# Row statistics of a second layer norm taken from VectorE to ScalarE

## Chip, core and metric

One core of a Trainium2 chip runs the whole program in one launch. The metric is the device time in microseconds (us), the median of several runs. The engines are TensorE (PE in the profile, its weight loads PEld), VectorE (DVE), ScalarE (ACT), GpSimd (POOL) and SyncE (SP, which only issues DMA transfers here).

## What is computed

Images of 3 x 224 x 224 are cut into patches of 16 x 16 and projected to 192 channels; the patches are ordered along a Hilbert curve (256 per image) and 77 text tokens are put behind them, 333 tokens for each of 32 images. Then come two residual steps, each on a layer norm of its input without gain or bias:

```
h = concat(patches(x), txt)
h = h + attention(layernorm(h))
h = h + experts(layernorm(h))
def layernorm(x, eps=1e-5): return (x - mean(x)) / sqrt(var(x) + eps)
```

The attention is a dynamic convolution: a depthwise convolution over 9 neighbours and small products give scores, a softmax over the 9 taps gives weights, and these weight a window of 9 projected values. The expert step sends each token to the best 2 of 8 experts (192 to 2 x 512 to 192, with silu) and adds the weighted results back.

## The kernel before

The program has two blocks. The first, the token stage, handles the images in 16 pairs; its later part works on 8 groups (NG) of 4 images. The second block, the expert stage, walks a list of tiles of gathered tokens; it holds no layer norm.

**A pair p (two images).** TensorE projects the patches (`patch`, L1157); DVE writes them with their bias to a row buffer (`patches_out`, L733), beside the text that SP loads. ACT makes the mean and the variance of each row in two passes with an accumulator (`moments`: L528 for the scaled minus mean, L535 for the mean of squares), six rows a partition; GpSimd turns them into a scale and a shift (`layer_norm`, L421 to L427, called by `pair_norm`); ACT applies them (`normalise`, L554). TensorE transposes (L1169), ACT copies the transposes out (`tiles_out`, L565 and L566) and DVE makes the low halves (`low_tiles`, L752). TensorE does the convolution (`conv`, L1183), the values (`values`, L1196 and L1201) and the scores (L1215); DVE combines (`attend`, L743); ACT copies values and scores to the row buffer (`values_out`, L574; `scores_out`, L584 and L586). SP stores the rows to DRAM.

**A group g (four images, two pairs).** A partition holds 11 rows (R) of a group: its scores `kb`, a window of values `vx` and the hidden rows `hg`. DVE does the softmax (L772 to L786, with ACT's L623 in between) and then, per slice of rows, nine products (`tap`, L792) and nine sums (L810) into `hg` (`window`). There are two slices, rows 0 to 5 and 6 to 10. After each slice `slice_stats` (L824) takes the statistics of the second layer norm from `hg`: one `bn_stats` (L827) and one `bn_aggr` (L834) a row. The first `bn_stats` raises `window_done`, the last `bn_aggr` raises `aggr2_done`. GpSimd's `slice_norm` waits for `aggr2_done` and makes scale and shift; ACT's `normalise_slice` (L596) applies them into `xn`; `high_parts` (L607) makes fp16 copies, GpSimd's `low_parts` (L444, L445) their rests. TensorE transposes `xn` in six steps and multiplies with the gate's weights (`logits`, `route`: L1231, L1245, L1247), with ACT's copies (`routing_out`, L617) in between; DVE chooses the best two (`top_two`) and each token's slot (`offsets`, `places`); GpSimd scatters the rows to the experts' slots by indirect DMA (L139).

**Order.** Each engine's program is written out by hand for 8 iterations `it`, each with the pairs p = 2 it and p + 1, the softmax of group it - 1, the routing of group it - 2 and the scatters of group it - 3; what is left of the last groups follows behind the loop (the tail). An engine does its instructions in order. DVE's windows are a generator of which `part(n)` takes n steps between the other work; `slice_stats` is one such step. ACT's order in an iteration: values and moments of p + 1, `normalise_slice` of the first slice of group it - 2, the scores of p, `values_out(p + 1, 0)`, then the first three `routing_out` copies with four steps of `moments(p + 2)` behind each, `normalise_slice` of the second slice, the other copies, and so on. GpSimd ends an iteration with `slice_norm` of the first slice of group it - 1, and has `slice_norm` of the second slice of group it - 2 between two parts of the scatters. SP's window loads and stores of hidden rows wait for `window_done`.

The iteration's end on TensorE is `counts_before` (L1256, L1257). The routing interleaves with the convolution: the copies that L1245 waits for gate the next convolution steps.

Of the kernel before, what the change touches and what calls it, by code (L numbers as in the profile page):

```python
# [9 lines left out]
TI, TT, D = CURVE * CURVE, 77, 192  # L10
# [51 lines left out]
def build(nc, x, txt, wpatch, tokb, dw, pw, pwb, akA, akB, akb, ptA, ptB, ptb, wg, wgpair, W1, W2,  # L62
# [14 lines left out]
    def settled(eng):  # L77

        eng.sem_inc(passed, 1)

    top = ExitStack()
    with top:
# [63 lines left out]
        with st:  # L146
# [47 lines left out]
            mv2 = sb("mean_var2", [128, R, 2])  # L194
            rs2 = sb("rstd2", [128, 2, R])
            tmp2 = sb("tmp2", [128, 2, R])


            xTr = [sb(f"xTr{n}", [128, 3 * 128]) for n in range(2)]
# [63 lines left out]
            sum_out = sem("sum_out")  # L263
            window_done = sem("window_done")
            aggr2_done = sem("aggr2_done")
            xn_ready, xh_ready, xl_ready = sem("xn_ready"), sem("xh_ready"), sem("xl_ready")
            tr_ready, tr_evac, lg_ready, lg_read = sem("tr_ready"), sem("tr_evac"), sem("lg_ready"), sem("lg_read")
            routed = sem("routed")
# [26 lines left out]
            def last(p):  # L295
                return p == NPAIR - 1
# [111 lines left out]
            def _(pool):  # L408
# [25 lines left out]
                def slice_norm(g, s):  # L434
                    ss, n = slice(*SLICES[s]), NSL * g + s
                    pool.wait_ge(aggr2_done, n + 1)
                    wait(pool, xn_ready, n + 1 - NSL)
                    layer_norm(mv2[:, ss, 0], mv2[:, ss, 1], tmp2[:, :, ss], rs2[:, :, ss], SLICES[s][1] - SLICES[s][0],
                               ln2_step, NLN * n)

                def low_parts(g, s):
                    ss, x16 = slice(*SLICES[s]), xrow16[g % 2]
# [52 lines left out]
            def _(act):  # L495
# [20 lines left out]
                def moments(p):  # L516

                    u = p % 2
                    act.wait_ge(h_in_rows, 2 * p + 2)
                    act.wait_ge(txt_loaded[u], 16 * (p // 2 + 1))  # L520
                    wait(act, ln_step, NLN * p)
                    wait(act, tq_ready, 3 * p - 3)
                    settled(act)

                    def spare(n):
                        return qn[u][:, n // 2, n % 2 * D:(n % 2 + 1) * D]
                    for n in range(6):
                        ins = nc.scalar.activation(spare(n), rowb[u][:, n // 2, n % 2, D:2 * D], ACT.Identity,  # L528
                                                   scale=-1 / (D * ROOT), accum_out=mean[:, n:n + 1])
                        if n == 5:  # L530
                            ins.then_inc(mean_done, 1)
                        yield
                    act.wait_ge(mean_done, p + 1)
                    for n in range(6):
                        ins = nc.scalar.activation(spare(n), rowb[u][:, n // 2, n % 2, D:2 * D], ACT.Square,  # L535
                                                   bias=mean[:, n:n + 1], scale=1 / ROOT, accum_out=var[:, n:n + 1])
                        if n == 5:
                            ins.then_inc(var_done, 1)
                        yield
# [37 lines left out]
                def scores_out(p):  # L577
                    u = p % 2
                    for c in range(3):
                        act.wait_ge(kern_ready, 3 * p + c + 1)  # L580
                        if c == 0:
                            wait(act, row_stored[u], 64 * (p // 2))
                        T = CT[c]
                        nc.scalar.mul(rowb[u][0:T, c, :, 2 * D:2 * D + HA * K],  # L584
                                      bankN[0:T, 0:2 * HA * K].rearrange("p (m k) -> p m k", m=2), 1 / CSCALE)
                        nc.scalar.mul(rowb[u][0:T, c, :, 2 * D + HA * K:ROW],  # L586
                                      bankN[0:T, 2 * HA * K:2 * H * K].rearrange("p (m k) -> p m k", m=2), 1 / CSCALE)\
                          .then_inc(kern_evac, 1)

                def normalise_slice(g, s):  # L590
                    n = NSL * g + s
                    act.wait_ge(ln2_step, NLN * (n + 1))
                    wait(act, xl_ready, n + 1 - NSL)
                    wait(act, tr_ready, NQ * g)
                    for r in range(*SLICES[s]):
                        ins = nc.scalar.activation(xn[:, r, :], hg[g % 2][:, r, :], ACT.Identity,  # L596
                                                   bias=rs2[:, 1, r:r + 1], scale=rs2[:, 0, r:r + 1])
                    ins.then_inc(xn_ready, 1)

                def high_parts(g, s):  # L600
                    act.wait_ge(xn_ready, NSL * g + s + 1)
                    if s == 0:
                        wait(act, rows_sent, g - 1)
                        if g == 1:
                            act.wait_ge(fill_done, 16 * NFILL)
                    ss = slice(*SLICES[s])
                    nc.scalar.copy(xrow16[g % 2][:, ss, 0:D], xn[:, ss, :]).then_inc(xh_ready, 1)  # L607
# [13 lines left out]
                def exponentials(g):  # L621
                    act.wait_ge(sc_ready, g + 1)
                    nc.scalar.activation(kb[g % 2][:, :, :], kb[g % 2][:, :, :], ACT.Exp).then_inc(sc_exp, 1)  # L623
# [7 lines left out]
                tiles_out(0)  # L631
                for it in range(NG):
                    p = 2 * it
                    second = moments(p + 1)
                    if it:
                        values_out(p, 0)
                    for _ in range(6):
                        next(second)
                    if it:
                        values_out(p, 1)  # L640
                    all_of(second)
                    if it > 1:
                        normalise_slice(it - 2, 0)
                    if it == 0:
                        normalise(1)
                        values_out(0, 0)
                        values_out(0, 1)
                    values_out(p, 2)
                    if it > 1:
                        high_parts(it - 2, 0)  # L650
                    if it:
                        normalise(p + 1)
                    if it == 1:
                        act.wait_ge(empty_set, 2)
                        fill(0)
                    if it == 2:
                        fill(2)
                    if it:
                        exponentials(it - 1)
                    tiles_out(p + 1)  # L660
                    scores_out(p)
                    following = iter(()) if last(p + 1) else moments(p + 2)
                    values_out(p + 1, 0)
                    if it > 1:
                        routing_out(it - 2, 0, AFTER, following)
                        values_out(p + 1, 1)
                        normalise_slice(it - 2, 1)
                        routing_out(it - 2, AFTER, NQ, following)
                    else:
                        for _ in range(6):  # L670
                            next(following, None)
                        values_out(p + 1, 1)
                        all_of(following)
                    values_out(p + 1, 2)
                    if not last(p + 1):
                        normalise(p + 2)
                    if it == 1:
                        fill(1)
                    if not last(p + 1):
                        tiles_out(p + 2)  # L680
                    if it > 1:
                        gate_exponential(it - 2)
                    scores_out(p + 1)
                    if it > 1:
                        high_parts(it - 2, 1)
                normalise_slice(NG - 2, 0)
                high_parts(NG - 2, 0)
                routing_out(NG - 2, 0, AFTER)
                exponentials(NG - 1)
                normalise_slice(NG - 2, 1)  # L690
                routing_out(NG - 2, AFTER, NQ)
                high_parts(NG - 2, 1)
# [23 lines left out]
            def _(dve):  # L716
# [105 lines left out]
                    yield  # L822

                def slice_stats(g, s):  # L824
                    settled(dve)
                    for r in range(*SLICES[s]):
                        ins = V.bn_stats(stats2[:, r, :], hg[g % 2][:, r, :])  # L827
                        if r == SLICES[s][0]:
                            ins.then_inc(window_done, 1)
                    a = done(ins)  # L830
                    after(a)
                    settled(dve)
                    for r in range(*SLICES[s]):
                        ins = V.bn_aggr(mv2[:, r, :], stats2[:, r, :])  # L834
                    ins.then_inc(aggr2_done, 1)
# [813 lines left out]
```

## Time and profile before

| | us |
|---|---|
| median of 3 runs | 1398.11 |
| lowest, highest | 1396.71, 1400.33 |
| profiled execution, span from first to last instruction | 1437.1 |
| busy in it: PE, DVE, ACT, POOL | 1152.1, 990.7, 571.0, 672.5 |

The profile is of one execution, whose span is all that the page tells of its time; the runs were timed apart from it. Busy time is that of instructions on the engine; an idle stretch is named by what ended it, with an arrow. A row of the timeline merges like instructions that follow each other (xN). The granted clock of TensorE is given as a share: 1.00 is 2.4 GHz, 0.5 is 1.2 GHz. "Issue" is a wait that the profile puts to nothing that it shows.

### The profile page before, as it was taken

Reading aid. Unit: us, or ns where it says so; the run is one execution under the profiler, and the core shown is the slowest. Engines: PE = TensorE matmul, PEld = TensorE weight load, DVE = VectorE, ACT = ScalarE, POOL = GpSimd, SP = SyncE. Lnnn points to the kernel's source line nnn. Section 1 sums busy time; section 2 is a strip of 40 time slices with the busy share of each in tenths; the row PEclk is TensorE's granted clock in tenths of the full one; section 3 lists DMA queues with packets and bytes.
Section 4 is the critical chain, followed back from the end, with each engine's and each line's share of the span. In section 5 each row is a group of like instructions: output and inputs, shape, how many; then the busy total and the mean of one; then the engine's idle time right before and its main releaser. Section 6 shows DMA issues by size and latency. Waiting matters only on the chain. (4 is left out here: it accounts for less than half of the span.)

```text
span 1437.1 us, 32220 instructions
## 1 busy us (share of the span) xinstructions
PE 1152.1 (80%) x9280; PEld 959.0 (67%) x9281; DVE 990.7 (69%) x2207; ACT 571.0 (40%) x1685; POOL 672.5 (47%) x534
## 2 busy tenths in 40 slices
PE   5898796886779698675363089999999999999995
PEld 4676575665557576554233068888888888888995
DVE  5117938996979969699997367666666666666663
ACT  2433354544425354252124045444444444444442
POOL 1000220663655546375677626455545455454554
PEclk9899797997979889785685589999999999999998
DMA  9069994655626555454912174544444444444442
GB/s 312 7 171 323 329 320 136 177 162 130 187 91 187 132 153 133 108 141 123 308 45 65 54 138 57 64 63 51 61 64 53 61 63 56 59 59 58 65 63 29
DMA packets 210933, 174.42 MB, mean 121 GB/s; under 512 B 118233, under 2 KB 194439, under 8 KB 210849
## 3 DMA queue, kind: packets, MB, share of 16 engines
q1 hardware_dynamic: 166592, 114.66, 32.6%
q0 software_dynamic: 34000, 33.80, 14.4%
q10 hardware_dynamic: 10256, 24.88, 4.7%
q8 instruction: 47, 0.77, 0.2%
q14 instruction: 38, 0.30, 0.1%
HBM read 69.39 MB, written 87.89 MB: 109 GB/s over the span
## 5 line engine op out<-in xcount | busy, mean ns | idle before, releaser
L1421 POOL DMA_INDIRECT out<-yb,meta x175 | 287.6, 1644 | 302.0 <-DMA out<-yb,meta 173.7
L139 POOL DMA_INDIRECT expert_inputs<-slot_rows,slots x176 | 223.1, 1268 | 68.5 <-issue 59.1
L1448 ACT ACTIVATE silu<-bankG 128x256 f32<-128x256 f32 (+1 forms) x368 | 137.1, 373 | 295.6 <-PE bankG L1530 292.6
L1490 DVE TENSOR_TENSOR hidden<-silu,bankU 128x256 f32<-128x256 f32 (+1 forms) x368 | 150.0, 408 | 132.6 <-PE bankU L1530 84.0
L1183 PE MATMUL bankK<-normedT,conv_w 128*128 128x333 f16 x1296 | 229.9, 337 | 10.9 <-DVE normedT L752 5.6
L1183 PEld LDWEIGHTS bankK<-normedT,conv_w 128*128 128x128 f16 x1296 | 139.1, 110 | 82.5 <-DVE normedT L752 6.6
L810 DVE TENSOR_TENSOR hidden_group<-hidden_group,prod 128x960 f32<-128x960 f32 (+1 forms) x135 | 175.4, 1299 | 0.5
L792 DVE TENSOR_TENSOR prod<-window_values,kb 128x960 f32<-128x960 f32 (+1 forms) x135 | 173.4, 1291 | 3.4
L1543 PE MATMUL bankY<-expert_weights,hidden_high 128*128 x700 | 172.4, 246 | 0.9
L1544 PE MATMUL bankY<-expert_weights,hidden_high 128*128 x700 | 172.7, 247 | 0.0
L1545 PE MATMUL bankY<-expert_weights,hidden_low 128*128 x700 | 172.2, 246 | 0.0
L1444 ACT CAST hidden_high<-hidden 128x256 f16<-128x256 f32 (+1 forms) x368 | 142.9, 388 | 52.0 <-DVE hidden L1490 50.0
L1484 DVE TENSOR_TENSOR hidden_low<-hidden,hidden_high 128x256 f16<-128x256 f32 (+1 forms) x368 | 150.3, 408 | 13.4 <-ACT hidden_high L1444 1.5
L1526 PE MATMUL bankG<-xeT,expert_weights 128*128 128x256 f16 (+1 forms) x368 | 99.1, 269 | 59.4 <-DMA xeT<-expert_inputs 50.2
L421 POOL TENSOR_TENSOR tmp<-variance,pool_constants 128x6 f32<-128x6 f32 x16 | 8.4, 524 | 279.7 <-ACT normed L535 279.7
L1157 PE MATMUL bankH<-wp_sb,patches 128*128 128x192 f32 x768 | 129.6, 330 | 10.4 <-DMA tokb_sb<-in_tokb 10.4
L1157 PEld LDWEIGHTS bankH<-wp_sb,patches 128*128 128x128 f32 x768 | 127.4, 193 | 10.1 <-DMA tokb_sb<-in_tokb 10.1
L1465 DVE TENSOR_SCALAR yb<-bankY,slot_weight 128x192 f32<-128x192 f32 x175 | 65.3, 413 | 65.8 <-PE bankY L1545 65.8
L1526 PE MATMUL bankU<-xeT,expert_weights 128*128 128x256 f16 (+1 forms) x368 | 99.1, 269 | 0.1
L1529 PE MATMUL bankG<-xeT,expert_weights 128*128 128x256 f16 (+1 forms) x368 | 98.8, 269 | 0.0
L1528 PE MATMUL bankG<-xeT,expert_weights 128*128 128x256 f16 (+1 forms) x368 | 98.8, 268 | 0.0
L1530 PE MATMUL bankG<-xeT,expert_weights 128*128 128x256 f16 (+1 forms) x368 | 98.7, 268 | 0.0
(202 smaller groups left out, 2445.2 us busy)
## 6 DMA issues: line engine op xcount, KB each, us to landing
patches<-in_x SPq DMA_DIRECT2D x16, 1536.0 KB, 9.0
expert_inputs<-slot_rows ACTq DMA_DIRECT2D x6, 3430.0 KB, 20.1
token_rows<-rowbuf SPq DMA_DIRECT2D x32, 492.0 KB
window_values<-token_rows SPq DMA_DIRECT2D x32, 264.0 KB
hidden_group<-token_rows SPq DMA_DIRECT2D x32, 264.0 KB
window_values<-token_rows SPq DMA_DIRECT2D x32, 192.0 KB
kb<-token_rows SPq DMA_DIRECT2D x32, 148.5 KB
token_rows<-rowbuf SPq DMA_DIRECT2D x32, 148.0 KB
```

The costliest lines, as they stand in the source:

```text
L139: nc.gpsimd.indirect_dma_start(out=xslots[:, :], out_offset=bass.IndirectOffsetOnAxis(ap=idx[g % 2][:, k, r:r + 1], axis=0), in_=xrow[g % ...
L792: return V.tensor_tensor(to[:, 0:(hi - lo) * D].rearrange("p (a d) -> p a d", d=IPG), vx[g % 2][:, (lo + k) * D:(hi + k) * D].rearrange("p ...
L810: added[k] = done(V.tensor_tensor(acc, acc, prod[k % 2][:, 0:(hi - lo) * D], ALU.add))
L1157: mm = T_.matmul(bankH[c][:, m * D:(m + 1) * D], xb[u][:, m, kc * TI + c * 128:kc * TI + c * 128 + 128], wp_sb[:, kc, :], start=(kc == 0), ...
L1183: mm = T_.matmul(bankK[(u + t) % 2][:, 0:L], conv_w[:, t // 2, part_, k, :], qT[u][:, half, t, k:k + L], start=(n == 0), stop=(n == 3 * K ...
L1421: nc.gpsimd.indirect_dma_start(out=out[:, :], out_offset=bass.IndirectOffsetOnAxis(ap=to, axis=0), in_=yb[v][:, c, :] if real else yb[v][0 ...
L1484: V.tensor_tensor(hl[v][:, j, 0:s], hf[j % 2][:, 0:s], hh[v][:, j, 0:s], ALU.subtract)\
L1490: V.tensor_tensor(hf[j % 2][:, 0:s], sg[j % 2][:, 0:s], bankU[j][:, 0:s], ALU.mult)\
L1526: T_.matmul(o, w(0, lo), high, start=True, stop=False)
L1543: T_.matmul(o, hh[v][:, j, cs], w(0, j), start=(j == 0), stop=False)
L1544: T_.matmul(o, hh[v][:, j, cs], w(1, j), start=False, stop=False)
L1545: mm = T_.matmul(o, hl[v][:, j, cs], w(0, j), start=False, stop=(j == NJ - 1))
```

## The change

For groups 0 to 6, `slice_stats` on DVE only raises `window_done` and returns; the statistics are made on ACT by a new function `slice_moments`, in the manner of `moments`: one pass for the scaled minus mean, a wait, one pass for the mean of squares, each into the accumulator, the elementwise result going to a new buffer that nothing reads. GpSimd's last factor changes for these groups, as the mean comes scaled and negative. Group 7 keeps its `bn_stats`. In ACT's order the first slice of group it - 2 is put at the iteration's head, the second behind `scores_out(p)`; group 6 is done in the tail.

```diff
+            spare2 = sb("spare_rows", [128, R, D])
...
+            mean2_done = sem("mean2_done")
...
-                               ln2_step, NLN * n)
+                               ln2_step, NLN * n, back=3 if g < NG - 1 else 2)
...
+                def slice_moments(g, s):
+                    n = NSL * g + s
+                    act.wait_ge(window_done, n + 1)
+                    wait(act, ln2_step, NLN * (n + 1 - NSL))
+                    settled(act)
+                    for r in range(*SLICES[s]):
+                        ins = nc.scalar.activation(spare2[:, r, :], hg[g % 2][:, r, :], ACT.Identity,
+                                                   scale=-1 / (D * ROOT), accum_out=mv2[:, r, 0:1])
+                    ins.then_inc(mean2_done, 1)
+                    act.wait_ge(mean2_done, n + 1)
+                    for r in range(*SLICES[s]):
+                        ins = nc.scalar.activation(spare2[:, r, :], hg[g % 2][:, r, :], ACT.Square,
+                                                   bias=mv2[:, r, 0:1], scale=1 / ROOT, accum_out=mv2[:, r, 1:2])
+                    ins.then_inc(aggr2_done, 1)
...
                 for it in range(NG):
                     p = 2 * it
+                    if it > 1:
+                        slice_moments(it - 2, 0)
                     second = moments(p + 1)
...
                     scores_out(p)
+                    if it > 1:
+                        slice_moments(it - 2, 1)
...
+                slice_moments(NG - 2, 0)
                 normalise_slice(NG - 2, 0)
...
                 exponentials(NG - 1)
+                slice_moments(NG - 2, 1)
                 normalise_slice(NG - 2, 1)
...
                 def slice_stats(g, s):
+                    if g < NG - 1:
+                        dve.sem_inc(window_done, 1)
+                        return
                     settled(dve)
```

## Rows read from the trace of the kernel before

**Rows 1.** The page: span and busy time of each engine.
```profile
span 1437.1 us, 32220 instructions
...
PE 1152.1 (80%) x9280; PEld 959.0 (67%) x9281; DVE 990.7 (69%) x2207; ACT 571.0 (40%) x1685; POOL 672.5 (47%) x534
```

**Rows 2.** Stretches: start:end, length; each engine's busy time, PE clock, DMA share, GB/s.
```profile
core 0: us, PE busy (x) PEld busy (x) DVE busy (x) ACT busy (x) POOL busy (x), PEclk, DMA share, GB/s
425.40:510.80 85.40, 66.70 (x431) 53.65 (x432) 72.36 (x114) 36.83 (x118) 46.56 (x42) 0.84 0.54 149
...
667.00:755.00 88.00, 38.99 (x122) 22.97 (x122) 81.09 (x146) 20.57 (x28) 60.41 (x46) 0.67 0.63 179
900.00:1400.00 500.00, 492.39 (x4930) 431.75 (x4928) 312.80 (x1015) 215.81 (x632) 252.88 (x158) 1.00 0.46 60
```

**Rows 3.** Timeline of PE, iteration it = 5: start, length, instruction, idle before it.
```profile
425.43 0.59 PE L1257 MATMUL bankN<-cnt,ones 128*128 128x16 f32 x2
...
465.33 0.29 PE L1245 MATMUL bankN<-wgA,xTr 128*128 128x8 f32 x2
...
471.64 0.39 PE L1245 MATMUL bankN<-wgA,xTr 128*128 128x8 f32 x2 [3.94 <-ACT xTr L617]
...
510.83 0.59 PE L1257 MATMUL bankN<-cnt,ones 128*128 128x16 f32 x2
```

**Rows 4.** Timeline of ACT, same iteration.
```profile
433.76 0.49 ACT L574 ACTIVATE rowbuf<-bankV 128x384 f32<-128x384 f32 x1 [8.01 <-PE bankV L1201]
434.24 0.36 ACT L528 ACTIVATE normed<-rowbuf 128x192 f32<-128x192 f32 x1
434.51 0.19 ACT L528 ACTIVATION_READ_ACCUMULATOR normed<-rowbuf 128x1 f32 x1
434.60 0.35 ACT L528 ACTIVATE normed<-rowbuf 128x192 f32<-128x192 f32 x1
...
439.13 0.45 ACT L535 ACTIVATE normed<-rowbuf,scaled_minus_mean 128x192 f32<-128x192 f32 x1
...
462.89 0.49 ACT L574 ACTIVATE rowbuf<-bankV 128x384 f32<-128x384 f32 x1 [5.54 <-issue]
...
469.73 0.36 ACT L528 ACTIVATE normed<-rowbuf 128x192 f32<-128x192 f32 x1 [5.32 <-DVE rowbuf L733]
```

**Rows 5.** Timeline of DVE, same iteration; the last row is from the tail.
```profile
432.61 0.56 DVE L743 SCALAR_TENSOR_TENSOR conv_attn<-bankK,pwb_sb,conv_attn 128x333 f32<-128x333 f32 x1 [7.81 <-PE bankK L1183]
...
462.36 1.40 DVE L827 BATCH_NORM_STATS2 stats<-hidden_group 128x6 f32<-128x192 f32 x5
...
464.26 1.36 DVE L782 TENSOR_REDUCE ksum<-kb 128x132 f32<-128x1188 f32 x1
...
468.57 1.01 DVE L733 TENSOR_TENSOR rowbuf<-bankH,tokb_sb 128x384 f32<-128x384 f32 x2
...
499.27 1.66 DVE L827 BATCH_NORM_STATS2 stats<-hidden_group 128x6 f32<-128x192 f32 x6
...
501.50 1.13 DVE L792 TENSOR_TENSOR prod<-window_values,kb 128x960 f32<-128x960 f32 x1
...
699.94 1.36 DVE L772 TENSOR_TENSOR kb<-kb,akb_sb 128x1188 f32<-128x1188 f32 x1
```

**Rows 6.** Waits of the whole span: who for whom, total us, times, longest.
```profile
ACT normedT L565 <- remote: 52.2, 4, 13.4
```

**Rows 7.** Timeline of ACT at the end of iteration it = 2.
```profile
247.64 0.44 ACT L565 CAST normedT<-bankT 128x333 f16<-128x333 f32 x1 [4.14 <-PE bankT L1169]
```

**Rows 8.** Timeline of POOL, iteration it = 5: the pair's norm.
```profile
441.94 0.39 POOL L421 TENSOR_TENSOR tmp<-variance,pool_constants 128x6 f32<-128x6 f32 x1 [11.82 <-ACT normed L535]
```

**Rows 9.** Timeline of POOL in the tail: scatters of groups 5 and 6.
```profile
688.81 1.95 POOL L139 DMA_INDIRECT expert_inputs<-slot_rows,slots  x1 [0.31 <-issue]
698.39 0.98 POOL L139 DMA_INDIRECT expert_inputs<-slot_rows,slots  x1 [7.64 <-issue]
699.68 0.98 POOL L139 DMA_INDIRECT expert_inputs<-slot_rows,slots  x1 [0.30 <-issue]
...
739.21 1.09 POOL L139 DMA_INDIRECT expert_inputs<-slot_rows,slots  x1 [3.31 <-DVE slots L927]
```

## The prediction, made before the change was run

> **What bounds the kernel now.** The page comes first [rows 1]. VectorE (DVE) is busy for 990.7 us of a span of 1437.1 us and ScalarE (ACT) for 571.0, so ACT has room. Shares over the whole span hide that there are two stages, so the table of stretches comes next [rows 2]. From 900 to 1400 us, in the expert stage, TensorE is busy 492.39 of 500 us at a granted clock of 1.00. No norm statistics are made there, and that stage stays as it is. Everything that the change can move lies in the first 830 us.
>
> The order of the token stage's work is fixed on every engine. One steady iteration (it = 5), from one count matmul to the next, takes 85.4 us [rows 3], and TensorE is neither always busy nor at full clock in it: 66.70 us busy, granted clock 0.84 [rows 2]. The row to see is the wait of 3.94 us before L1245 at 471.64, ended by a copy of ACT [rows 3]. That copy stands in ACT's order behind four steps of `moments`, and the first of those, at 469.73, had waited 5.32 us for DVE's `patches_out` of 468.57 [rows 4, 5]. DVE is late because it worked without a gap since 432.61, and 1.90 us of that went to the statistics of the second slice, 462.36 to 464.26 [rows 5]. So DVE, by way of ACT, sets when TensorE goes on.
>
> After the last group of patches DVE is the bound outright: 81.09 of 88 us busy between 667 and 755 [rows 2].
>
> **Profiled time and measured time.** The profiled span is 39.0 us longer than the median of the runs, 1398.11. The expert stage, 98% busy at full clock, cannot have been much shorter in those runs, so most of the 39 us lie in the token stage. The waits table has a candidate: four waits of ACT at L565, 52.2 us in all [rows 6]. The same place in iteration 2 (it = 2, the loop counts from 0) waits 4.14 us [rows 7]; four of these are 16.6 us, and the excess, 35.6 us, is near 39. I think that these four stalls, 8.9 us each, are mostly the profiled execution's own. Without them an iteration takes 76.5 us, of which DVE is busy 72.36 [rows 2]: DVE is then within about 4 us of being the bound.
>
> **The change, part by part.** (1) *DVE loses* statistics of two slices a group: 501.50 - 499.27 = 2.23 us for six rows, 464.26 - 462.36 = 1.90 us for five [rows 5]. That is 4.13 us a group, 28.9 us for seven groups: the most that it can bring.
>
> (2) *ACT gains* two passes a slice. The change's two activations are those of `moments`, L528 and L535, in shape, accumulator and bias. One of the first takes 0.36 us and the next starts as it ends (434.60), the reading of the accumulator (0.19) lying across the two; one of the second takes 0.45 [rows 4]. That is 0.81 us a row: 4.9 us for six rows, 4.1 for five. With the wait between the passes, which no row shows alone, I take 5.0 and 4.2. The lower bound is 4.9 and 4.1; the upper one has every piece standing alone, 0.36 + 0.19 + 0.45 + 0.19 = 1.19 us a row, 7.1 and 6.0 us. I stay near the lower one, since `moments` itself runs at that pace. ACT, 36.83 us busy of 85.40 [rows 2], has the room.
>
> (3) *First slice, head of the iteration.* ACT has nothing to do for 8.01 us before 433.76, waiting for TensorE's values [rows 4]. The new 5.0 us stand there. Their input is older: the first slice's window ended on DVE by 499.27 [rows 5], 12 us before the next iteration's head (510.83) [rows 3]. Cost: nothing; cover: that wait. If it shrinks to under 5.0 us, the excess delays `values_out`. GpSimd (POOL) norms this slice at the end of its iteration, and now waits there for ACT; behind it stands the pair's norm, which already waits 11.82 us [rows 8], so that is covered too. What DVE saves here is lost in the profiled execution: DVE next waits 7.81 us for TensorE at 432.61 [rows 5].
>
> (4) *Second slice, behind `scores_out`.* ACT is free from 457.35, its queue then holding `values_out` (462.89), the first routing copy, `moments` and the second copy. DVE ends the window at 462.3; ACT now works until 466.5, does `values_out` and the first copy by 467.5. TensorE, which took that copy without waiting at 465.33 [rows 3], now waits some 2.2 us. In return DVE reaches `patches_out` 1.9 us earlier, its four steps follow at 467.7, the second copy is done near 469.6, and TensorE passes L1245 at about 469.6 in place of 471.64. Gain: 2.0 us an iteration; one wait is split into two shorter ones. POOL gets the statistics 2.2 us later than from DVE (466.5 against 464.3); the normalisation that needs its norm stands behind all of `moments` and a further `values_out` in ACT's order, so this is hidden. SP's stores and loads that wait for `window_done` start some tenths earlier: nothing.
>
> (5) *How often.* Iterations 3 to 6 have this pattern (four times); in iteration 2 DVE waits for DMA instead, so 0. Per iteration the gain is at least 0 and at most 4.1 (if DVE is the bound all the way). The profiled rows give 2.0; with the long stalls gone, DVE's 4.1 count more. I take 2.8 between the two: 11.2 us.
>
> (6) *Tail.* Iteration 7's second slice and both of group 6 (1.9 + 2.2 + 1.9 = 6.0 us) leave DVE where it is the bound. But what follows passes through POOL: it starts the scatters of group 6 at 739.21 after 3.31 us of waiting for DVE's slots [rows 9]. POOL's own readiness, 735.9, moves by the slice that group 6's first norm now gets from ACT: 5.0 - 2.2 = 2.8 us later, less DVE's lead of 1.9 there, so 0.9 later. The scatters then start at 736.8 and not at 739.21: 2.4 of the 6.0 us are left, and POOL is late next.
>
> Sum: 11.2 + 2.4 = 13.6 us. From 1398.1 that gives **1384.5 us**. For the profiled execution, with its stalls kept, 2.0 an iteration and the tail give 8.0 + 2.4 = 10.4 us: a span of about 1427. No other time of that execution is shown, so the step from it to the runs is the 39 us above.
>
> A row and a rule that speak against part (6): POOL's scatters take 1.95 us beside DVE's window products (688.81) and 0.98 us where the statistics ran (698.39), after a stop of 7.64 us that ends as they begin [rows 9]. The page "GPSIMD Engine Reference" of the Trainium skill, section "1. Specifications", says that GpSimd's SBUF interfaces are shared with VectorE and contend with its instructions that have two SBUF inputs. By that rule the four scatters from 698.39 on lose their quiet stretch. Their price is 4 x 0.97 = 3.9 us, from the two rows. But the scatter of 699.68 lies beside the score sums that follow (L772 at 699.94, two inputs) [rows 5] and takes 0.98 as well, so the trace speaks for no price, and I take none.
>
> **The rivals.** (a) *DVE's time turns into waiting.* If TensorE's own chain (convolution, patches, transposes, ACT's copies) holds the iteration whatever DVE does, as the 7.81 us of waiting suggest [rows 5], the steady 11.2 us vanish and only the tail is left: 1395.7 us, no change. Against it: the 3.94 us wait does end on a chain that starts in DVE.
>
> (b) *ACT's queue becomes the wait*, on the slower side. Place: `slice_moments` of the second slice, with `values_out` and both copies behind it. TensorE passes L1245 9.3 us after the window's end now and 7.3 us after it by part (4); the rival decides from the point where the slice costs over 2.0 us more than the 4.2. The bound of 6.0 uses 1.8 of that. Pieces standing alone, and a supposed 1 us of settling at each pass, would make it 8.0: 1.8 us lost an iteration, and in the head 9.1 us against a slot of 8.0, 1.1 lost. Four iterations: +11.6, less the tail's 2.4: 1407 us. For it: ACT issues in order; against it: the pace of `moments` [rows 4].
>
> (c) *POOL loses its quiet stretches* in the tail: four scatters at 1.95 us and not at 0.98 [rows 9], 3.9 us off the gain, so 1384.5 + 3.9 = 1388.4 us. This is the page's rule of part (6). For it the 1.95 and 7.64 us; against it, POOL's order leaves it slack elsewhere [rows 8].
>
> That the change does nothing is no rival: the statistics leave DVE by a plain return.
>
> **How the numbers follow.** A change of 0.3%, 4.2 us, is about what a measurement can tell from none. My forecast gets 0.68, (a) 0.16, (b) 0.10, (c) 0.06. Forecast and (c) are faster: 0.74; (a) is the same: 0.16; (b) slower: 0.10. The range: at the low end all of DVE's 4.1 us in four iterations and 6.0 in the tail, 16.5 + 6.0 = 22.5, so 1375.6; at the high end (a) with half of its tail gone, 1397. The bounds of ACT's price lie inside. Left out are (b) and a remnant of the low side.
>
> **What would show it.** Right: no statistics rows on DVE before 750 us; ACT's two passes at 0.36 and 0.45 us a row in the head's idle slot; TensorE's wait before L1245 split, the later one under 1 us; `patches_out` about 2 us earlier in the iteration; the tail's DVE stretch 6 us shorter but the first scatter of group 6 only some 2.4 us earlier. Wrong: DVE's wait at the iteration's head longer by all that it saved (a); ACT's passes over 6 us with TensorE waiting for `values_out` or the first copy (b); POOL's scatters at 1.95 us through the tail (c). The forecast fails if the iteration from count matmul to count matmul is not at least 1.5 us shorter.

## The result and the profile after

The changed kernel takes 1403.12 us (median of 20 runs, 1396.66 to 1407.60), the kernel before 1397.99 on the same chips (20 runs, 1395.71 to 1402.72). The ratio is 1.0029, interval 1.0017 to 1.0042: **slower by 5.1 us**, where 13.6 us of gain were forecast. The ratio is made from all runs and is not the quotient of the two medians; by it the loss is about 4 us (2.4 to 5.9). The spread has doubled too: the standard deviation is 3.6 us, before 1.7.

The page of the changed kernel, its span and busy times, answering to [rows 1]:

```profile
span 1396.6 us, 32374 instructions
...
PE 1152.1 (82%) x9280; PEld 958.6 (69%) x9281; DVE 963.3 (69%) x2053; ACT 631.1 (45%) x1993; POOL 676.8 (48%) x534
```

The work moved as planned: VectorE has 154 instructions and 27.4 us less than in [rows 1] (28.9 forecast; 24.7 less than the 988.0 us of e1, below), ScalarE 60.1 us more (77 rows at 0.81 us would be 62.4).

The profile of before that the prediction had was a bad yardstick, so the kernel before was profiled once more (e1, below). From here on, "before" means that execution, span 1393.8 us. The stretches of one steady iteration each, before and then after (two of one execution, one long one of a second execution, e5); the columns are start:end, length, then busy us of PE, PEld, DVE, ACT, POOL with instruction counts, then granted clock, DMA share, GB/s:

```profile
401.50:476.80 75.30, 62.46 (x431) 50.79 (x431) 71.67 (x115) 36.67 (x118) 49.15 (x43) 0.93 0.61 169
```

The changed kernel, first profile:

```profile
329.00:402.70 73.70, 64.13 (x430) 51.90 (x431) 66.40 (x91) 45.35 (x162) 47.90 (x42) 0.92 0.62 171
402.70:479.20 76.50, 66.64 (x430) 53.44 (x430) 70.35 (x96) 45.42 (x162) 47.70 (x43) 0.88 0.61 169
```

The changed kernel, second profile:

```profile
326.30:407.40 81.10, 69.28 (x431) 56.38 (x431) 70.46 (x95) 45.27 (x162) 50.97 (x42) 0.86 0.57 159
```

Read the first busy column and the clock. TensorE does the same 430 matmuls, but needs 62.46 us for them before, and 64 to 69 us after, at a lower granted clock. An iteration was 75.3 us; now it is 73.7, 76.5 or 81.1.

Where the clock goes is seen in TensorE's timeline, in the same iteration (it = 5) before, and after. These rows answer to [rows 3]:

```profile
435.92 1.45 PE L1183 MATMUL bankK<-normedT,conv_w 128*128 128x333 f16 x9 [1.84 <-DVE normedT L752]
...
441.01 0.29 PE L1245 MATMUL bankN<-wgA,xTr 128*128 128x8 f32 x2
...
441.60 1.44 PE L1183 MATMUL bankK<-normedT,conv_w 128*128 128x333 f16 x9
442.87 0.49 PE L1231 MATMUL bankT<-identity,group_normed 128*128 128x128 f32 x3
448.62 0.59 PE L1245 MATMUL bankN<-wgA,xTr 128*128 128x8 f32 x2 [5.26 <-ACT xTr L617]
...
453.11 1.44 PE L1183 MATMUL bankK<-normedT,conv_w 128*128 128x333 f16 x9
```

The changed kernel's timeline of the same place:

```profile
437.37 1.45 PE L1209 MATMUL bankK<-normedT,conv_w 128*128 128x333 f16 x9 [1.34 <-DVE normedT L775]
...
442.12 0.49 PE L1257 MATMUL bankT<-identity,group_normed 128*128 128x128 f32 x3
445.79 0.60 PE L1271 MATMUL bankN<-wgA,xTr 128*128 128x8 f32 x2 [3.18 <-ACT xTr L634]
...
447.10 2.67 PE L1209 MATMUL bankK<-normedT,conv_w 128*128 128x333 f16 x9
...
450.20 0.43 PE L1271 MATMUL bankN<-wgA,xTr 128*128 128x8 f32 x2
```

Before, TensorE waits at one of these two routing copies, the second (448.62, 5.26 us), and what follows is slow: the two matmuls of 448.62 take 0.59 us where those of 441.01 took 0.29. Nine convolution matmuls stand ahead of the wait, at full clock: 1.44 us. After, that wait is gone (450.20 has no bracket), but TensorE waits 3.18 us at the *first* copy, and the same nine matmuls now come behind the wait and take 2.67 us. The slow stretch begins one block of work earlier. The granted clock by stretch, after (the second and third lines are the wait and what follows it; columns: start:end, length, PE busy, clock, DMA share, GB/s):

```profile
437.40:442.60 5.20, 5.20 (x39) 1.00 0.63 187
442.60:445.80 3.20, 0.02 (x2) 0.91 0.84 231
445.80:450.20 4.40, 4.40 (x19) 0.50 1.01 344
450.20:454.60 4.40, 4.40 (x21) 0.50 1.15 187
```

ScalarE's timeline says why the first copy is late; it answers to [rows 4]:

```profile
433.69 0.22 ACT L588 ACTIVATE rowbuf<-bankN 77x72 f32<-77x72 f32 x1
440.83 0.36 ACT L598 ACTIVATE spare_rows<-hidden_group 128x192 f32<-128x192 f32 x1 [6.93 <-DVEq L849]
...
442.70 0.45 ACT L603 ACTIVATE spare_rows<-hidden_group,mean_var 128x192 f32<-128x192 f32 x1
...
444.91 0.47 ACT L576 ACTIVATE rowbuf<-bankV 128x384 f32<-128x384 f32 x1
445.28 0.46 ACT L634 COPY xTr<-bankT 128x384 f32<-128x384 f32 x1
...
447.74 0.45 ACT L634 COPY xTr<-bankT 128x384 f32<-128x384 f32 x1
```

ScalarE stands idle for 6.93 us until VectorE's window ends, does the two passes from 440.83 to 445.0 (4.2 us, as forecast), and only then `values_out` and the first copy. The second copy is ready by 448.19 (447.74 + 0.45), as the plan wanted, but TensorE comes for it at 450.20 only, 2.0 us later.

Starts of the count matmul, read from the timelines, give the length of each iteration; "tail" is from iteration 7's count matmul to the first expert matmul. Each line is one execution, and an execution can lie at either end of its kernel's spread: those of e2, e9 and e14 were the slowest of their runs, those of e15 and of the first profile after (1398.64 us) among the quicker ones:

```
                                it 3   it 4   it 5   it 6   it 7   tail
before (e1)                     74.8   75.4   75.3   75.1   71.6   164.4
after, first profile            76.0   73.7   76.5   75.2   69.3   167.0
after, second (e5)              74.5   81.1   75.2   79.2   69.5   167.5
no statistics (e2)              74.4   73.4   73.5   74.2   69.2   170.5
copy first (e7)                 73.7   73.0   74.9   73.7   70.3   169.8
extra matmuls (e9)              75.5   81.8   79.1   79.1   68.4   166.8
tail only (e10)                 75.0   75.3   75.2   74.9   71.5   167.2
copy first, 2nd slices (e13)    72.2   74.1   74.6   73.9   70.4   164.4
ScalarE's passes added (e14)    81.0   76.4   80.6   75.3   71.5   164.6
groups 0 to 5 only (e15)        75.8   73.8   76.1   75.1   69.4   163.7
```

### The profile page after: what moved, and what is told of

Same layout as the page of the kernel before. It is cut to its first block and busy times, and to the rows that moved or that the text cites. A ratio compares the mean times of both kernels' runs of the same rounds, so it can differ in the third digit from the quotient of the medians.

```text
span 1396.6 us, 32374 instructions
## 1 busy us (share of the span) xinstructions
PE 1152.1 (82%) x9280; PEld 958.6 (69%) x9281; DVE 963.3 (69%) x2053; ACT 631.1 (45%) x1993; POOL 676.8 (48%) x534
## 5 line engine op out<-in xcount | busy, mean ns | idle before, releaser
L139 POOL DMA_INDIRECT expert_inputs<-slot_rows,slots x176 | 219.3, 1246 | 69.0 <-issue 59.6
L815 DVE TENSOR_TENSOR prod<-window_values,kb 128x960 f32<-128x960 f32 (+1 forms) x135 | 179.3, 1334 | 4.3
L833 DVE TENSOR_TENSOR hidden_group<-hidden_group,prod 128x960 f32<-128x960 f32 (+1 forms) x135 | 170.1, 1260 | 0.5
L1552 PE MATMUL bankG<-xeT,expert_weights 128*128 128x256 f16 (+1 forms) x368 | 99.1, 269 | 59.3 <-DMA xeT<-expert_inputs 50.3
L1552 PE MATMUL bankU<-xeT,expert_weights 128*128 128x256 f16 (+1 forms) x368 | 99.1, 269 | 0.1
L1554 PE MATMUL bankG<-xeT,expert_weights 128*128 128x256 f16 (+1 forms) x368 | 98.7, 268 | 0.0
L1556 PE MATMUL bankU<-xeT,expert_weights 128*128 128x256 f16 (+1 forms) x368 | 98.7, 268 | 0.0
L1555 PE MATMUL bankG<-xeT,expert_weights 128*128 128x256 f16 (+1 forms) x368 | 98.7, 268 | 0.0
```

Of the source, the lines that this page charges most:

```text
L139: nc.gpsimd.indirect_dma_start(out=xslots[:, :], out_offset=bass.IndirectOffsetOnAxis(ap=idx[g % 2][:, k, r:r + 1], axis=0), in_=xrow[g % ...
L815: return V.tensor_tensor(to[:, 0:(hi - lo) * D].rearrange("p (a d) -> p a d", d=IPG), vx[g % 2][:, (lo + k) * D:(hi + k) * D].rearrange("p ...
L1552: T_.matmul(o, w(0, lo), high, start=True, stop=False)
L1554: T_.matmul(o, w(1, lo), high, start=False, stop=False)
L1555: T_.matmul(o, w(0, F1 + lo), both, start=False, stop=False)
L1556: T_.matmul(o, w(1, F1 + lo), both, start=False, stop=True).then_inc(ready, 1)
```

## The experiments

Ratios are to the kernel before, measured on the same chip in the same job; medians of before lay between 1396.8 and 1398.0 us.

**e1, the kernel before again.**

> The kernel before, unchanged, for a second profile. The prediction took four waits of ScalarE at L565 (35.6 us beyond what iteration 2 shows) as that one execution's own, and an iteration of 76.5 us without them. If so, this profile shows waits of about 4 us there and a span near 1398 us, and its iterations can be laid beside those of the changed kernel (76.5, 75.2 us). If the stalls belong to the kernel, they are here again and the span is near 1437 us.

Span 1393.8 us. The long waits are gone: at L565 ScalarE waited 52.2 us [rows 6] and 26.2 us more for TensorE in the first profile, 78.4 in all, and 41.6 here. Three rows of its waits table: over the whole span, to be laid beside [rows 6], and, in one iteration (401.5 to 476.8), VectorE's longest wait and TensorE's:

```profile
ACT normedT L565 <- PE bankT L1169: 41.6, 16, 7.6
...
DVE kb L772 <- DMA window_values<-token_rows: 1.4, 1, 1.4
...
PE bankN L1245 <- ACT xTr L617: 5.3, 1, 5.3
```

So the four stalls were that one execution's own. VectorE is busy 71.67 of 75.30 us and waits 1.4: by its share it is the bound. That this is not the whole story is e2's finding.

**e2, no statistics at all for groups 0 to 6.** Left out: those statistics; mean 0 and variance 1 stand in for them.

```diff
 def slice_moments(g, s):
+    return
...
+V.memset(mv2[:, :, 0], 0.0)
+V.memset(mv2[:, :, 1], 1.0)
...
 if g < NG - 1:
     dve.sem_inc(window_done, 1)
+    dve.sem_inc(aggr2_done, 1)
     return
```

> Groups 0 to 6 have no statistics on any engine (mean 0 and variance 1 are set once); all the rest stays. My theory (the prediction's sum was right about VectorE, and ScalarE's own passes eat it): the time falls by 11 to 16 us, to 1382 to 1387. Rival (VectorE's time turns into waiting, the prediction's (a)): it falls by 0 to 3 us, and VectorE's waits for TensorE and DMA grow by about the 4 us an iteration that it is spared.

1393.76 us, ratio 0.9965 (0.9948 to 0.9981), 1387.7 to 1397.7: 3.2 us faster than before, where the theory wanted 11 to 16. Iterations 3 to 6 fall from 300.6 us in all to 295.5: 1.3 us each of 4.13 taken away. VectorE's longest wait in one iteration (401.1 to 474.6):

```profile
DVE kb L798 <- DMA window_values<-token_rows: 2.8, 1, 2.8
```

The wait for the window's DMA has doubled. That transfer is issued when ScalarE has written the last scores, so its date is set by TensorE and ScalarE; VectorE only arrives earlier to wait for it. In this iteration VectorE is busy 3.45 us less than before (68.22 against 71.67) and idle 1.65 us more (5.28 against 3.63), and the iteration is 1.8 us shorter. Over the four iterations two thirds of the 4.13 us bring nothing: rival (a) in large part. The four iterations of e7 and e13 come to the same 295 us, which looks like their floor. The whole time is not bounded by this kernel: e13 below is 3 us quicker.

The tail of this execution is 6 us longer than before (170.5 us). GpSimd's timeline there:

```profile
707.85 1.36 POOL L425 TENSOR_TENSOR rstd<-tmp,pool_constants 128x6 f32<-128x6 f32 x1
709.28 9.93 POOL L427 TENSOR_TENSOR tmp<-mean_var,rstd 128x6 f32<-128x6 f32 x1
719.29 0.20 POOL L429 TENSOR_TENSOR rstd<-tmp,pool_constants 128x6 f32<-128x6 f32 x1
```

VectorE's timeline beside it:

```profile
708.64 3.54 DVE L124 SCALAR_TENSOR_TENSOR expert_weights<-window_values,expert_weights 128x352 f16<-128x352 f32 x8
712.10 7.04 DVE L124 SCALAR_TENSOR_TENSOR expert_weights<-expert_weights 128x352 f16<-128x352 f32 x16
```

A step that takes 0.20 us in e1 (715.31) took 9.93 and ended as VectorE's two-input splitting of weights ended (712.10 + 7.04 = 719.14).

**e3 and e4, one slice each.** Of the two calls of `slice_moments` only that of the first (e3) or the second slice (e4) is left; the other slice is VectorE's.

> Only the first slice of a group (6 rows) is on ScalarE; the second stays on VectorE. ScalarE's passes stand in an idle slot at the iteration's head. If the loss of the whole change comes from ScalarE's queue around the second slice, this half is not slower than the kernel before: 1394 to 1398 us. If any ScalarE pass of about 5 us costs time wherever it stands, it is slower by about half of what the change lost, 1400 us or more.

> Only the second slice of a group (5 rows) is on ScalarE, behind scores_out; the first stays on VectorE. If ScalarE's queue there is the loss (values_out and the first routing copy stand behind it), this half carries all of it: 1402 to 1406 us. If the two halves share the loss, about 1400 us.

First: 1398.78 us, 1.0018 (0.9998 to 1.0038). Second: 1400.66 us, 1.0021 (1.0002 to 1.0040). Neither half brings a gain; the intervals overlap, so these two alone don't divide the loss. In e3, the iterations stay at 75.1 to 76.2 us: taking 2.2 us from VectorE there is worth nothing.

**e5, the changed kernel again.**

> The changed kernel, unchanged, for a second profile. Its times so far spread from 1396.7 to 1407.6 us. In the profile of the kernel without statistics one three-operand step of GpSimd's norm (128x6) took 9.93 us while VectorE split the expert weights, against 0.20 us elsewhere. Theory: the long executions of the changed kernel have such a step too. If this execution is above 1402 us, GpSimd shows one small tensor_tensor of 4 to 10 us after 700 us that the first profile did not show, and the steady iterations are as in the first profile (about 75.4 us). Rival: the long executions lose their time in the steady iterations (over 77 us each) by a lower granted clock.

This execution took 1408.06 us, and the theory fell: no step of GpSimd was stopped anew, but two iterations were long, 81.1 and 79.2 us. TensorE's timeline in the first of them:

```profile
369.14 0.39 PE L1271 MATMUL bankN<-wgA,xTr 128*128 128x8 f32 x2 [3.17 <-ACT xTr L634]
...
369.83 1.44 PE L1209 MATMUL bankK<-normedT,conv_w 128*128 128x333 f16 x9
...
377.96 0.83 PE L1257 MATMUL bankT<-identity,group_normed 128*128 128x128 f32 x3 [2.56 <-ACT group_normed L613]
```

The granted clock of the same stretch (the first and third lines are the two waits):

```profile
366.00:369.10 3.10, 0.00 (x0) 1.00 0.92 200
369.10:375.40 6.30, 6.26 (x47) 1.00 1.01 314
375.40:378.00 2.60, 0.04 (x1) 1.00 1.17 197
378.00:382.00 4.00, 4.00 (x19) 0.51 0.88 176
...
390.00:394.00 4.00, 4.00 (x16) 0.50 0.25 82
394.00:398.00 4.00, 4.00 (x22) 0.86 0.15 50
```

Here the clock survives the first wait, and falls behind a second one, for the group's normalised rows (2.56 us; 1.13 in the first profile). From 378 to about 395 TensorE works without a gap at 0.50: convolution, routing and the first of the next patches.

**e6 and e8, VectorE's splitting of weights held back**, in the changed kernel and in that before:

```diff
 slice_stats(g, 1)
+dve.wait_ge(xl_ready, NSL * NG - 1)
 for e in range(EARLY):
```

> The changed kernel, with VectorE's splitting of the first expert weights held back until GpSimd has made the last group's norms and the low parts of its first slice. If GpSimd's stop beside that splitting is what widens and lengthens the changed kernel's times, the long executions go and so does a stop of some 4 us that every profile shows (low_parts 5.2 us against 0.9): 1392 to 1398 us, spread under 5 us. If the loss lies in the steady iterations, the time stays near 1403 us.

> The kernel before, with the same holding back of VectorE's splitting as in the run of the changed kernel. If the splitting stops GpSimd in this kernel as well (low_parts 5.2 us against 0.9 in one of its slices), it gains about 4 us: 1392 to 1394 us. If the later splitting is needed by what follows (the top two of the last group), nothing is gained or up to 5 us lost.

1404.56 us, 1.0036 (1.0018 to 1.0054), and 1397.07 us, 0.9997 (0.9985 to 1.0010): no effect in either. The stop itself goes: GpSimd's step beside the splitting (`low_parts`, 128x384) takes 0.91 us in both, where it took 5.21 after and 5.22 before. So the splitting stops GpSimd, but that is not what makes the changed kernel long.

**e7, the first copy ahead of the passes.**

```diff
-slice_moments(it - 2, 1)
 following = ...
 values_out(p + 1, 0)
-routing_out(it - 2, 0, AFTER, following)
+routing_out(it - 2, 0, 1)
+slice_moments(it - 2, 1)
+for _ in range(4):
+    next(following, None)
+routing_out(it - 2, 1, AFTER, following)
```

> The changed kernel, with the second slice's two passes moved on ScalarE behind values_out and the first routing copy, into the idle time before patches_out. If ScalarE's queue there (and the half clock that TensorE runs at behind the wait) is what eats VectorE's time in the steady iterations, these become as short as without any statistics (73.5 to 74.4 us against 75.4), 4 to 6 us in all: 1397 to 1399 us. If it is not, the time stays near 1403 us.

1393.41 us, 0.9971 (0.9960 to 0.9981), 1392.1 to 1397.4: 9.7 us less than the changed kernel from an exchange of places on one engine, better than expected. The four iterations take 295.3 us, as without any statistics (295.5). Its ScalarE, in the same iteration:

```profile
437.01 0.48 ACT L634 COPY xTr<-bankT 128x384 f32<-128x384 f32 x1 [0.55 <-PE bankT L1259]
437.39 0.37 ACT L598 ACTIVATE spare_rows<-hidden_group 128x192 f32<-128x192 f32 x1
...
441.02 0.44 ACT L603 ACTIVATE spare_rows<-hidden_group,mean_var 128x192 f32<-128x192 f32 x1
...
442.83 0.36 ACT L530 ACTIVATE normed<-rowbuf 128x192 f32<-128x192 f32 x1 [1.28 <-DMA rowbuf<-in_txt]
```

The passes fit between the first copy and `moments`, with 1.28 us to spare. TensorE then waits at the second copy alone, as before, but 3.97 us and not 5.26:

```profile
444.74 0.59 PE L1273 MATMUL bankN<-wgA,xTr 128*128 128x8 f32 x2 [3.97 <-ACT xTr L634]
```

ScalarE makes the same passes here as in the changed kernel, so it is their place and not their number that costs.

**e9, extra matmuls in the wait.**

```diff
+if n == 1 and g < NG - 2:
+    for _ in range(20):
+        T_.matmul(bankK[0][:, 384:512], conv_w[:, 0, 0, 0, :], qT[1][:, 0, 0, 0:128], start=False, stop=False)
 if n:
     route(g, n - 1)
```

> The changed kernel; in iterations 2 to 7 TensorE does 20 extra matmuls (128 columns each, into unused columns, output unchanged) where it otherwise waits 3.2 us for the first routing copy. Theory: the change's loss is TensorE's time at half clock behind that wait (two long iterations of 79 and 81 us had 12 us or more at half clock behind it). If so, the clock holds longer, no iteration is over 77 us, and the time falls towards the run with the copy first: 1394 to 1399 us. Rival: the clock falls only because of the later waits, or the extra matmuls merely lengthen the block: 1403 us or more.

1408.08 us, 1.0069 (1.0054 to 1.0084): the rival. With the extra matmuls in the first wait the *long* iteration is the rule (81.8, 79.1, 79.1). TensorE's two waits in iteration 5, and its granted clock behind the first and around the second:

```profile
452.82 0.39 PE L1275 MATMUL bankN<-wgA,xTr 128*128 128x8 f32 x2 [2.06 <-ACT xTr L634]
...
462.00 0.55 PE L1257 MATMUL bankT<-identity,group_normed 128*128 128x128 f32 x3 [1.48 <-ACT group_normed L613]
```

```profile
453.00:457.00 4.00, 4.00 (x21) 0.57 0.98 359
457.00:461.00 4.00, 3.52 (x28) 1.00 1.14 200
461.00:465.00 4.00, 3.00 (x20) 0.81 1.02 186
465.00:469.00 4.00, 4.00 (x21) 0.50 0.47 104
```

A wait of 2.06 us is left, and the clock falls behind it all the same (0.57), comes back (1.00), falls once more behind the wait of 1.48 us for the group's normalised rows, and stays at 0.50 to 477. A wait of that length doesn't decide it alone: in e1 TensorE waits 1.49 us at this place (456.03) and the clock from 456 to 460 is 1.00. What decides it stays open.

**e10, group 6 alone on ScalarE** (the tail), and **e15, groups 0 to 5 alone**: `g == NG - 2` or `g < NG - 2` in `slice_stats`, `slice_norm` and the calls.

> Only the statistics of group 6 are on ScalarE, which is made after the last iteration; groups 0 to 5 stay on VectorE as before. The prediction gave the tail a gain of 2.4 us. The profiles since show GpSimd waiting for ScalarE's passes there, and the stretch from iteration 7's count matmul to the experts' first matmul 2.6 us longer than before (167.0 against 164.4 us). If that is the tail's own loss, this kernel is 1.5 to 4 us slower than the kernel before: 1399 to 1401 us; if the tail gains, 1395 us.

> The change for groups 0 to 5 only; group 6 stays on VectorE. The tail's loss alone was 3.0 us (1401.0 against 1397.95). If the two parts add up, this is 3 us under the changed kernel: about 1400 us, with the same spread (some executions at 1404 or more). If the steady part carries the whole loss, it is 1403 us.

The tail alone: 1401.00 us, 1.0020 (1.0010 to 1.0031), 3.0 us lost, as expected. Groups 0 to 5 alone: 1398.35 us, 1.0006 (0.9985 to 1.0026), 1393.3 to 1406.7; 1.5 us, not told from nothing, and with the wide spread. 3.0 + 1.5 makes 4.5 of the 5.1 us. GpSimd's timeline in e10, at the start of group 6's two norms:

```profile
631.68 1.02 POOL L423 TENSOR_TENSOR tmp<-mean_var,pool_constants 128x6 f32<-128x6 f32 x1 [2.31 <-ACT spare_rows L603]
...
664.40 1.17 POOL L423 TENSOR_TENSOR tmp<-mean_var,pool_constants 128x5 f32<-128x5 f32 x1 [1.96 <-ACT spare_rows L603]
```

The second of them in GpSimd's timeline before (e1):

```profile
659.88 0.87 POOL L421 TENSOR_TENSOR tmp<-mean_var,pool_constants 128x5 f32<-128x5 f32 x1
```

GpSimd waits 2.31 and 1.96 us for ScalarE, where it waited 0.54 us for VectorE at the first norm and not at all at the second. The second pair of passes starts late: ScalarE's order puts it behind the last group's exponential. The traces of e3 and e4 part the two: with the first norm alone on ScalarE (e3, a wait of 2.31 us) the tail is 165.2 us, with the second alone (e4, 3.25 us) 169.0. These are single executions, but they point at the second.

**e11 and e12, the tail of the version with the copy first**: group 6 back on VectorE (e11), or its second slice's passes put ahead of that exponential (e12).

> The second slice's passes behind the first routing copy (as in that run), and only groups 0 to 5 on ScalarE; group 6 stays on VectorE, as before the change. If the tail's loss is that of ScalarE's passes for group 6, this keeps the steady gain of 4 to 6 us and the tail of the kernel before: 1389 to 1392 us. If the tail only gets what the steady iterations lose or gain, it equals the run with the copy first, 1393 us.

> As the run with the copy first, all seven groups on ScalarE, but in the tail the second slice of group 6 has its passes ahead of the last group's softmax exponential (for which ScalarE waits 17 us). If ScalarE's order in the tail is what makes GpSimd late, 2 us are won: 1390 to 1392 us. If the first slice's passes (4.0 us of GpSimd's waiting) are what counts, nothing changes: 1393 us.

1392.41 us, 0.9961 (0.9948 to 0.9975), and 1396.07 us, 0.9981 (0.9960 to 1.0002). e11 is near the expected range. e12 spreads from 1388.7 to 1401.5, and its time settles nothing; I did not find what divides its executions. Its trace (1394.12 us) does bear on the tail: GpSimd starts the second norm without a wait (661.09), where it waits 1.97 us in e7, and the tail is 162.7 us against 169.8. But its four iterations take 299.0 us against e7's 295.3. Nor is a longer tail always ScalarE's doing: e11's, with group 6 on VectorE, is 166.7.

**e13, second slices of groups 0 to 5 only, copy first.**

> As the run with the copy first and groups 0 to 5, but only the second slices (5 rows) on ScalarE; the first slices stay on VectorE. Theory: the first slice's 2.2 us are worth nothing, as VectorE waits for the window's DMA right behind it, so this keeps the whole steady gain: iterations of 73 to 75 us and 1391 to 1394 us. If the first slice matters, the iterations are back at 74.5 to 75.4 us and the time at 1395 us or more.

1390.74 us, 0.9948 (0.9927 to 0.9968): **faster than both kernels**. Iterations 3 to 6 take 294.8 us in all, the tail 164.4, as before. All of the gain comes from 5 of the 11 rows. That the tail stays short here, where e2, e7 and e11 lose 2 to 6 us in it, is not explained.

**e14, ScalarE's passes on top of VectorE's statistics** (second slices, groups 0 to 5, at the place of the change; their results are unused).

> The kernel before with all its statistics on VectorE, and on top of them ScalarE's two passes for the second slices of groups 0 to 5, at the place where the change put them, their results unused. This is ScalarE's side alone. If the wait for the first copy and the half clock behind it are the price, the iterations are 2 to 6 us longer than the 75.2 us of before, and the time is 1405 to 1420 us. If ScalarE's passes there cost nothing, it is 1397 to 1399 us.

1403.81 us, 1.0025 (1.0004 to 1.0046), 1396.1 to 1412.0. The profiled execution has iterations of 81.0 and 80.6 us beside 76.4 and 75.3: the place alone makes the long iterations, relief of VectorE or not. Five of its twelve times lie at 1396 to 1397 us, so the long iterations don't come in every execution. The median lies just below the range named.

## Why the prediction failed

The direction was wrong; two steps carry it.

**Part (4), the second slice.** Place, order and ScalarE's 4.2 us were as forecast; so was the exchange of one wait for another: 3.18 us at the first copy (2.2 forecast), none at the second. What failed is "Gain: 2.0 us an iteration": the sum puts the work between the two copies at the pace that it had before, and has no term for TensorE's clock behind the new wait. The block from the last nine matmuls of the first convolution on (437.37 after, 435.92 before) reaches the second route after 12.83 us, and before after 12.70. The route, nine matmuls and transposes between the two copies take 4.41 us at clock 0.50 and took 2.35 at 1.00 (441.01 to 443.36): 2.06 us, which eats the 2.08 us by which the waiting fell (5.26 to 3.18). That is rival (b)'s place, but its price is TensorE's clock and not a slower ScalarE. In some iterations a further wait, on ScalarE's normalisation, brings the longer fall (e5), 4 to 6 us each. e7 undoes the order and has the gain; e14 keeps the order without the relief of VectorE and has the loss; e9 has a shorter wait at the first copy (2.06 us) and longer iterations, which go with its long stretch at 0.50. So the price is set by the clock behind a wait, and not by the wait's length. Why the clock falls at one wait in one iteration and at another in the next is not shown.

**Part (6), the tail.** Forecast: 2.4 us won, since GpSimd's wait of 3.31 us for VectorE's slots was taken for slack [rows 9]. Measured: 3.0 us lost (e10). The slots are themselves the end of a chain that starts in GpSimd's norm: ScalarE's normalisation, TensorE's transposes, VectorE's top two. The sum looked at group 6's first norm only (0.9 us later) and gave the second no term. With GpSimd waiting 2.31 and 1.97 us for ScalarE at the two, the slots come later as well: after, GpSimd still waits 3.30 us for them, but until 698.48 in place of 695.76. That the second norm is the one that counts is suggested by e3, e4 and e12, not shown by their times.

**Part (5), how often.** 2.8 us an iteration was taken between 0 and 4.1, since VectorE would count for more without the stalls; it did not: with all statistics gone it is 1.3 (e2). The part that VectorE's spared time has on the path is the second slice's; the first slice's turns into waiting (e3, e13), as part (3) had it for the stalled execution only. I let VectorE's share, 72 of 76 us, count for more than the row that showed what it waits for.

**What held.** Part (1): 27.4 of 28.9 us left VectorE (24.7 against e1). Part (2): 0.35 and 0.44 us a row. Part (3): the first slice stands in the head's idle time, with 2.4 us left there. The 39 us of the profiled time: the stalls did not come back (e1), and an iteration takes 75.2 us (76.5 forecast). Rival (c) had no part, and to take no price for it was right: the ten scatters of the stretch behind the slots take 17.8 us after (698.48 to 716.27) and 17.6 before (695.76 to 713.39).

Two rules are to be read beside this. The Trainium skill, "Perfetto Trace Analysis", section "Identifying the Most-Contended Engine", says to optimise the engine of highest occupancy first. Here that was VectorE, 95% of an iteration; taking 4.13 us from it gave 1.3. The measurement decides: occupancy named the engine, but only its work on the chain through the second copy counted. The Trainium skill, "GPSIMD Engine Reference", section "1. Specifications", says that GpSimd shares its SBUF interfaces with VectorE and contends with two-input instructions. e2's step of 9.93 us agrees, at a place that the prediction did not look at.

## What to carry to other kernels

Before a step is put into an in-order queue, look at what stands directly behind it, and put it behind the item that another engine will want next: here one exchange of places was worth 9.7 us. When a wait moves, cost the work behind its new place at half of TensorE's clock as well (here 4.41 us for 2.35). And measure a kernel with the suspected work left out (e2) before moving it: a busy share of 95% hid that two thirds of the time could not be had in the steady iterations. It is no bound on the whole time, as e13 shows.

## What the runs showed of the hardware

TensorE can stay at half clock while it works without a gap: 378 to 394 us in e5, busy 4.00 of 4.00 us in each stretch, clock 0.50. Matmuls put into an idle stretch of 3.2 us (e9) did not keep the clock up behind it (0.57 from 453 to 457) and lengthened the time, by 5.0 us against the changed kernel's 1403.12. And a small GpSimd instruction can be stopped for as long as VectorE's run of two-input instructions lasts: 9.93 us in place of 0.20 (e2); with that run moved away, a step that took 5.2 us takes 0.91 (e6, e8).
